# Copying the first half's MLP sums out of their banks with ScalarE, and a signal per bank at the end

## The chip, the cores and the metric

The kernel runs on one NeuronCore of one Trainium2 chip. The metric is the device time of one execution in microseconds (us), the median of several runs. A profile of one execution is at hand beside the times. In it PE is the TensorE matmul row, PEld its weight loads, DVE is VectorE, ACT ScalarE, POOL GpSimd, SP SyncE; SPq is the queue on which SyncE issues DMAs.

## The reference

A network of two layers on 1024 tokens of 256 channels. Each layer is an attention-like part and a feed-forward part, each with its own layer norm, shift, scale and gate. Layer 0 has a state-space mixer and a mixture of 64 experts, layer 1 a sliding-window attention and a dense MLP of width 2048 whose weights come as 4-bit codes with scales. The change touches only the last step, the MLP of layer 1 and its residual:

```
gate = einsum('th,nh->tn', xt, Wg)
up   = einsum('th,nh->tn', xt, Wu)
gelu = tanh(0.797885 * (gate + 0.044715 * gate**3)) * gate * 0.5 + gate * 0.5
out  = einsum('tn,hn->th', gelu * up, Wd)
x    = x + gb * out          # gb: one value per channel
```

## The kernel before

The whole program is written by hand with one instruction stream per engine and semaphores between them. Tokens are 8 tiles of 128 (T = 8), channels 256 (DM), the MLP width 16 blocks of 128 (NT = 16).

**The MLP loop.** It has 32 steps, n = 0 to 31. The first 16 work on tokens 0 to 511 (half 0), the last 16 on tokens 512 to 1023 (half 1); within a half each step takes one block of the width. In step n TensorE does the gate and up products (L1869, 12 matmuls of 512 columns, since each product is made of three with operands split in a high and a low part) into banks 2(n%3) and 2(n%3)+1, and signals `mgu_mm`. ScalarE applies Gelu to the gate bank (L844, signal `gl_ready`), VectorE multiplies by the up bank (L1291), rounds the product to its high part (L1240) and subtracts to get the low part (L1293, signal `it_ready`). TensorE runs one step ahead: it issues the gate and up products of step n and then `mlp_down(n - 1)`, the down projection of the step before (L1845, 12 matmuls of 256 columns), which waits for `it_ready`. The down projection adds into banks 6 and 7 over the 16 steps of a half; each bank holds the sums of two token tiles, side by side. After its 12 matmuls it signals `dn_mm`.

**The end of a half.** After step 15 and after step 31 VectorE waits for the half's last down projection (`dn_mm` at n + 1, L1300). It then takes the half's four tiles one after the other: L1305 multiplies the bank's 256 columns by the gate row `mod[1][:, 5, :]` into the scratch tile `tmp2`, L1306 adds that to `x` and signals `fin_ready`. L1306 waits for L1305 (`link` adds a signal and a wait on VectorE itself), and L1305 of the next tile waits for the L1306 before it, since `tmp2` is one buffer. TensorE's first down projection of half 1, `mlp_down(16)`, waits for `fin_ready` at 4 (L1840), as it overwrites banks 6 and 7. SyncE waits for `fin_ready` at t + 1 and stores tile t, for t = 0 to 7 (L360, L361), and then for all stores.

```
if n % NT == NT - 1:
    half = n // NT
    dve.wait_ge(dn_mm, n + 1)
    for i in range(4):
        t = 4 * half + i
        if t >= 1:
            dve.wait_ge(fin_ready, t)
        link(dve.tensor_tensor(tmp2, bank[6 + i // 2][...], mod[1][:, 5, :], ALU.mult))
        dve.tensor_tensor(x[:, t, :], x[:, t, :], tmp2, ALU.add).then_inc(fin_ready, 1)
```

**Order on the engines.** Each engine runs its stream in order. On VectorE the tiles of half 0 stand between the products of step 15 and those of step 16. On ScalarE nothing stands between the Gelus of this stretch. GpSimd's last work of the loop, splitting weights for block 15, comes before step 15 is over. Before the loop ScalarE's function table for Gelu is loaded by hand, once (L839).

Of the kernel before, what the change touches and what calls it, by code (L numbers as in the profile page):

```python
# [8 lines left out]
def adaln_two_layers(nc, x_in, w_in, w_out, gate_w, wgu, wd, wmod, ccol, cols, rows, sinks, rope, consts,  # L9
# [6 lines left out]
    ALU = mybir.AluOpType  # L16
    ACT = mybir.ActivationFunctionType
# [4 lines left out]
    DM = x_in.shape[1]  # L22
# [9 lines left out]
    with ctx:  # L32
        def sem(name):
            return ctx.enter_context(nc.semaphore(name))
# [5 lines left out]
        bank = [ctx.enter_context(nc.psum_tensor(f"bank{i}", [P, 512], f32)) for i in range(8)]  # L40

        def at(offset, *dims, parts=P):

            n = int(np.prod(dims))
            assert offset + n <= ARENA, (offset, dims)
            v = arena[0:parts, offset:offset + n]
            if len(dims) == 2:
                v = v.rearrange("p (a b) -> p a b", b=dims[1])
            elif len(dims) == 3:
                v = v.rearrange("p (a b c) -> p a b c", b=dims[1], c=dims[2])  # L50
            return v
# [5 lines left out]
        def under(v, n):  # L57

            return v.unsqueeze(1).to_broadcast([v.shape[0], n, v.shape[1]])
# [7 lines left out]
        x = at(0, T, DM)  # L67
        h = at(2048, T, DM)
        mod = [at(4096, 6, DM), at(5632, 6, DM)]
# [26 lines left out]
        A0 = 10560  # L96
# [94 lines left out]
        tmp2 = at(A0 + 11008, DM)  # L191
# [3 lines left out]
        NT = MLP // P  # L195
# [48 lines left out]
        w12_mm, w12_ready, out_mm, mom4_ready, mom4_rstd = map(  # L244
            sem, ["w12_mm", "w12_ready", "out_mm", "mom4_ready", "mom4_rstd"])

        gl = [at(D0 + 512 * i, 512) for i in range(3)]
        it = [at(D0 + 1536 + 512 * i, 512) for i in range(3)]

# [21 lines left out]
        def rounded(v):  # L271
# [10 lines left out]
        h4_ready, h4T_mm, h4T_ready, mgu_mm, gl_ready, it_ready, dn_mm, fin_ready, out_stored = map(  # L282
            sem, ["h4_ready", "h4T_mm", "h4T_ready", "mgu_mm", "gl_ready", "it_ready", "dn_mm", "fin_ready", "out_stored"])
# [165 lines left out]
        def _(act):  # L449
# [27 lines left out]
            for s in range(T + 2):  # L477
# [3 lines left out]
                if 1 <= s <= T:  # L481
                    t = s - 1
# [4 lines left out]
                if s >= 2:  # L487
                    t = s - 2
# [4 lines left out]
                    for j in range(2):  # L493
                        ins = act.activation(junk[:, j, :], bank[t % 2][:, j * N:(j + 1) * N], ACT.Square,
                                             accum_out=ss[:, t, j:j + 1])
# [40 lines left out]
            for s in range(T + 2):  # L536
# [5 lines left out]
                if 1 <= s < T:  # L542
# [3 lines left out]
                    for i in range(H):  # L546
                        ins = act.activation(yo_s[:, i * HD:(i + 1) * HD], bank[4][:, i * HD:(i + 1) * HD], ACT.Copy, scale=ecs[:, s, i:i + 1])
                    ins.then_inc(yo_ready, 1)
                if 0 <= s - 2:
                    t = s - 2  # L550
# [6 lines left out]
                if 0 <= s - 1 < T:  # L557
                    t = s - 1
# [281 lines left out]
            for n in range(2 * NT):  # L840
                act.wait_ge(mgu_mm, n + 1)
                if n >= 3:
                    act.wait_ge(it_ready, n - 2)
                act.activation(gl[n % 3], bank[2 * (n % 3)][:, :], ACT.Gelu_apprx_tanh).then_inc(gl_ready, 1)  # L844
                if n == 1:
                    act.wait_ge(h4T_mm, T)
                    shifted_rows(T - 1, 2, bank[4]).then_inc(h4T_ready, 1)
        @block.vector
        def _(dve):
            chained = [0]  # L850

            def link(ins):

                chained[0] += 1
                ins.then_inc(dve_chain, 1)
                dve.wait_ge(dve_chain, chained[0])
# [16 lines left out]
            for t in range(T):  # L873
                ins = moments(x[:, t, :], t, mv[0])
# [55 lines left out]
            for q in range(T // 2):  # L930
                dve.wait_ge(bcT_mm, q + 1)
                both = bank[2][:, :].rearrange("p (t a b) -> p a t b", a=2, b=P)
# [4 lines left out]
            for i in range(2):  # L937
                for j in (1, 4):
                    if i or j == 4:
                        dve.tensor_scalar(mod[i][:, j, :], mod[i][:, j, :], 1.0, None, ALU.add)  # L940
                    g, a = mod[i][:, j + 1, :], gabs[:, j // 4, :]
# [3 lines left out]
                    ins = dve.scalar_tensor_tensor(g, g, -1.0, a, ALU.add, ALU.mult)  # L945
# [64 lines left out]
            for s in range(T + 3):  # L1010
# [5 lines left out]
                if 0 <= s - 2 < T:  # L1016
                    t = s - 2
# [25 lines left out]
                if 0 <= s - 1 < T:  # L1043
                    t = s - 1
# [242 lines left out]
            for n in range(2 * NT):  # L1287
                dve.wait_ge(gl_ready, n + 1)
                if n >= 3:
                    dve.wait_ge(dn_mm, n - 2)  # L1290
                link(dve.tensor_tensor(it[n % 3], gl[n % 3], bank[2 * (n % 3) + 1][:, :], ALU.mult))  # L1291
                link(high(it_hi[n % 3], it[n % 3]))
                dve.tensor_tensor(rounded(it[n % 3]), it[n % 3], rounded(it_hi[n % 3]), ALU.subtract).then_inc(it_ready, 1)  # L1293
                if n + 3 < NT:
                    weights_high(n + 3)
                if n == 8:
                    split_rows(4, 4)
                if n % NT == NT - 1:
                    half = n // NT
                    dve.wait_ge(dn_mm, n + 1)  # L1300
                    for i in range(4):
                        t = 4 * half + i
                        if t >= 1:
                            dve.wait_ge(fin_ready, t)
                        link(dve.tensor_tensor(tmp2, bank[6 + i // 2][:, (i % 2) * DM:(i % 2 + 1) * DM], mod[1][:, 5, :], ALU.mult))  # L1305
                        dve.tensor_tensor(x[:, t, :], x[:, t, :], tmp2, ALU.add).then_inc(fin_ready, 1)  # L1306
        @block.tensor
        def _(pe):
            def modulation(n):
# [17 lines left out]
            for s in range(T + 1):  # L1327
                if s < T:
# [3 lines left out]
                    for j in range(KC):  # L1332
                        ins = pe.transpose(bank[6 + s % 2][:, j * P:(j + 1) * P], un[:, s, j * P:(j + 1) * P], ident)
                    ins.then_inc(rowsT_mm, 1)
                if s >= 1:
                    t = s - 1
# [36 lines left out]
            for q in range(T // 2):  # L1373
# [3 lines left out]
                for i in range(2):  # L1377
                    pe.transpose(bank[2][:, 2 * i * P:(2 * i + 1) * P], bn[:, 2 * q + i, :], ident)
                    ins = pe.transpose(bank[2][:, (2 * i + 1) * P:(2 * i + 2) * P], bc[:, 2 * q + i, N:2 * N], ident)
# [14 lines left out]
            for i, row in enumerate((3, 4)):  # L1394
                for j in range(KC):
                    ins = pe.transpose(bank[4][:, (2 * i + j) * P:(2 * i + j + 1) * P], mod[0][:, row, j * P:(j + 1) * P], ident)
# [17 lines left out]
            for s in range(T + 3):  # L1414
# [27 lines left out]
                if 0 <= s - 2 < T:  # L1442
                    t = s - 2
                    pe.wait_ge(h2_ready, t + 1)
                    pe.wait_ge(yT_ready, t + 1)
                    for j in range(KC):
                        ins = pe.transpose(bank[6][:, j * P:(j + 1) * P], h[:, t, j * P:(j + 1) * P], ident)
                    ins.then_inc(rowsT_mm, 1)
                if 0 <= s - 3:
                    t = s - 3  # L1450
# [10 lines left out]
                if s < T:  # L1461
                    pe.wait_ge(M_ready, s + 1)
                    for i in range(H):
                        ins = pe.matmul(bank[3][:, i * HD:(i + 1) * HD], Lm[:, s % 2, i * P:(i + 1) * P], xs[:, s, i * HD:(i + 1) * HD],  # L1464
                                 start=False, stop=True, skip_group_check=True)
                    ins.then_inc(Yd_mm, 1)
                if 0 <= s - 1 < T:
                    t = s - 1
# [3 lines left out]
                    for j in range(4):  # L1472
                        ins = pe.transpose(bank[6][:, j * P:(j + 1) * P], zs[:, t, j * P:(j + 1) * P], ident)
                    ins.then_inc(yT_mm, 1)
                if 0 <= s - 2 < T:
                    t = s - 2
# [14 lines left out]
                if 0 <= s - 1 < T:  # L1491
                    t = s - 1
# [343 lines left out]
            def mlp_down(n):  # L1836
                half, i = n // NT, n % NT
                pe.wait_ge(it_ready, n + 1)
                if i == 0 and half == 1:
                    pe.wait_ge(fin_ready, 4)  # L1840
                for j in range(4):

                    hi, lo = (v[n % 3][:, j * P:(j + 1) * P] for v in (it_hi, it))
                    for k, (l, r) in enumerate(((hi, dn_hi[i]), (hi, wdn_s[:, i, :]), (lo, dn_hi[i]))):
                        ins = pe.matmul(bank[6 + j // 2][:, (j % 2) * DM:(j % 2 + 1) * DM], rounded(l), rounded(r),  # L1845
                                 start=i == 0 and j % 2 == 0 and k == 0, stop=i == NT - 1 and k == 2, skip_group_check=True)
                ins.then_inc(dn_mm, 1)

            for n in range(2 * NT):
                half, i = n // NT, n % NT  # L1850
# [87 lines left out]
```

## Time and profile before

| | us |
|---|---|
| three runs | 672.9, 673.79, 674.56 |
| median | 673.79 |
| span of the profiled execution, first to last instruction | 669.9 |
| median less that span | 3.89 |
| TensorE busy in the span | 585.9 |
| VectorE busy | 467.2 |
| ScalarE busy | 316.7 |

The profiled execution has no device time of its own beside its span; the span leaves out what lies before the first and after the last instruction, so it is compared with other spans, and a difference of spans is carried over to the median. "Idle before" in brackets is the time for which the engine had nothing to do before an instruction, with what ended it.

### The profile page before, as it was taken

What the parts mean: (1) busy time and instruction counts of PE and PEld (TensorE: products, weight loads), DVE (VectorE), ACT (ScalarE), POOL (GpSimd) and SP (SyncE); (2) the same over time, 40 slices, a digit from 0 to 9 for tenths busy, and PEclk for the clock granted to TensorE, in tenths of its full rate; (3) what the DMA queues carried; (4) which work ended last, traced back from release to release, by engine and by line L of the source; (5) the groups of instructions that cost most, each with busy time, mean ns of one, the idle gap of its engine ahead of it and who ended that gap; (6) DMA issues with size and microseconds to landing.
All of it is one profiled execution on the core that took longest, in us unless ns stands there. A gap on an engine that the chain in (4) does not pass through costs nothing.

```text
span 669.9 us, 10108 instructions
## 1 busy us (share of the span) xinstructions
PE 585.9 (87%) x3395; PEld 454.9 (68%) x3408; DVE 467.2 (70%) x999; ACT 316.7 (47%) x967; POOL 164.8 (25%) x228
## 2 busy tenths in 40 slices
PE   2899799978997999594669999999998899989995
PEld 0554466667886888382557777778776788878884
DVE  5847768777999998536886898798555557653444
ACT  1764366642322333203599999999975311111110
POOL 1124801020100010167744214000004356400000
PEclk9899899998998999686779999999999999999999
DMA  8200150300365999933335145000000000000000
GB/s 304 104 1 0 36 162 16 106 1 2 116 187 151 289 287 288 343 90 96 93 62 60 29 41 64 1 1 0 1 1 1 0 1 1 1 31 2 1 1 31
DMA packets 23362, 50.33 MB, mean 75 GB/s; under 512 B 5520, under 2 KB 8720, under 8 KB 22800
## 3 DMA queue, kind: packets, MB, share of 16 engines
q1 hardware_dynamic: 18960, 37.10, 17.9%
q0 software_dynamic: 4352, 12.59, 9.2%
q8 instruction: 28, 0.46, 0.3%
q14 instruction: 22, 0.18, 0.1%
HBM read 44.43 MB, written 5.24 MB: 74 GB/s over the span
## 4 chain that ended last, share of the span: by engine, by line
PE 56%; DVE 20%; ACT 14%; issue 5%; DMA 4%; SPq 1%; ACTq 0%; DVEq 0%
PE bank L1869 13%; PE bank L1845 7%; ACT arena L738 4%; PE bank L1320 3%; DVE spot L1055 3%; PE bank L1499 3%; PE bank L1515 3%; PE bank L1578 2%; PE bank L1688 2%; PE bank L1743 2%; PE bank L1464 2%; DMA arena<-in_w 2%; ACT arena L520 2%; ACT arena L709 1%; PE bank L1629 1%
## 5 line engine op out<-in xcount | busy, mean ns | idle before, releaser
L844 ACT ACTIVATE arena<-bank 128x512 f32<-128x512 f32 x32 | 19.2, 599 | 115.8 <-PE bank L1869 115.8
L1291 DVE TENSOR_TENSOR arena<-arena,bank 128x512 f32<-128x512 f32 x32 | 22.0, 687 | 60.4 <-ACT arena L844 60.4
L1515 PE MATMUL bank<-spot,h_hi 128*128 128x256 f32 x224 | 56.5, 292 | 5.8 <-DVE spot L1055 5.7
L446 POOL TENSOR_TENSOR low<-arena,gu_hi 128x128 fp32r<-128x128 f32 x56 | 26.0, 495 | 124.1 <-DVE dn_hi L1240 124.1
L1515 PE MATMUL bank<-spot,h 128*128 128x256 f32 x224 | 54.9, 285 | 0.0
L1515 PEld LDWEIGHTS bank<-spot,h_hi 128*128 128x128 f32 x224 | 43.2, 193 | 11.5 <-DVE spot L1055 11.1
L1869 PE MATMUL bank<-h_hi,low 128*128 128x512 f32 x128 | 50.4, 393 | 0.0
L1869 PE MATMUL bank<-h_hi,gu_hi 128*128 128x512 f32 x112 | 44.7, 399 | 1.8 <-issue 0.9
L1869 PE MATMUL bank<-h_low,gu_hi 128*128 128x512 f32 x112 | 44.4, 396 | 0.0
L429 POOL DMA_INDIRECT arena<-expert_out,arena x32 | 32.7, 1022 | 46.0 <-DVE arena L1147 23.1
L575 ACT ACTIVATE arena<-bank,arena 128x256 f32<-128x256 f32 x32 | 16.3, 560 | 58.5 <-PE bank L1515 55.2
L1515 PEld LDWEIGHTS bank<-spot,h 128*128 128x128 f32 x224 | 43.2, 193 | 0.0
L1845 PE MATMUL bank<-dn_hi,it_hi 128*128 128x256 f32 x128 | 36.8, 288 | 3.9 <-DVE it_low L1293 3.9
L409 POOL DMA_DIRECT2D expert_out<-arena x16 | 11.9, 746 | 109.2 <-ACT arena L588 109.2
L434 POOL DMA_INDIRECT arena<-expert_out,arena x32 | 35.0, 1094 | 9.8 <-issue 9.4
L1320 PE MATMUL bank<-arena 128*128 128x512 f32 (+1 forms) x96 | 37.4, 541 | 0.0
L1845 PE MATMUL bank<-dn_hi,it_low 128*128 128x256 f32 x128 | 36.7, 286 | 0.0
L1845 PE MATMUL bank<-low,it_hi 128*128 128x256 f32 x128 | 36.6, 286 | 0.0
L460 ACT ACTIVATE arena<-arena 128x1 f32<-128x1 f32 (+2 forms) x42 | 13.5, 320 | 46.4 <-DVE arena L1158 26.2
L1055 DVE TENSOR_TENSOR spot<-arena 128x512 fp32r<-128x512 f32 x56 | 34.9, 685 | 0.7 <-PE bank L1401 0.6
L738 ACT ACTIVATE arena<-bank,arena 128x128 f32<-128x128 f32 x64 | 28.2, 461 | 4.4 <-DVE arena L1211 4.4
L1845 PEld LDWEIGHTS bank<-dn_hi,it_hi 128*128 128x128 f32 x128 | 24.7, 193 | 6.0 <-DVE it_low L1293 4.8
(322 smaller groups left out, 1662.2 us busy)
## 6 DMA issues: line engine op xcount, KB each, us to landing
arena<-in_wgu SPq DMA_DIRECT2D x32, 384.0 KB, 4.2
arena<-in_wd SPq DMA_DIRECT2D x32, 192.0 KB, 5.2
expert_out<-arena POOLq DMA_DIRECT2D x16, 256.0 KB, 5.4
arena<-in_w SPq DMA_DIRECT2D x1, 2048.0 KB, 10.1
arena<-in_wmod SPq DMA_DIRECT2D x1, 1536.0 KB, 14.6
arena<-in_w_in SPq DMA_DIRECT2D x1, 1288.0 KB, 8.5
arena<-in_x SPq DMA_DIRECT2D x1, 1024.0 KB, 5.4
arena<-in_wmod SPq DMA_DIRECT2D x1, 1024.0 KB, 11.5
```

Of the source, the lines that this page charges most:

```text
L429: pool.indirect_dma_start(gath[t % 2][:, k, :], None, yex, bass.IndirectOffsetOnAxis(gather8[:, t, k:k + 1], 0), bounds_check=SLOTS - 1, o ...
L434: pool.indirect_dma_start(gath[t % 2][:, k, :], None, yex, bass.IndirectOffsetOnAxis(gather8[:, t, k:k + 1], 0), bounds_check=SLOTS - 1, o ...
L446: pool.tensor_tensor(rounded(w[:, j, cols]), w[:, j, cols], rounded(gu_hi[i][:, a, j]), ALU.subtract)
L738: act.activation(Pb[0][:, i, :], o[:, (i % 4) * P:(i % 4 + 1) * P], ACT.Exp, scale=rx[t % 2][:, 0 + i:0 + i + 1], bias=mx[0][:, i:i + 1], ...
L844: act.activation(gl[n % 3], bank[2 * (n % 3)][:, :], ACT.Gelu_apprx_tanh).then_inc(gl_ready, 1)
L1055: ins = dve.tensor_tensor(rounded(spot[g % 2][:, :, CAP * i:CAP * (i + 1)]), over(negpos[:, :, 4 * g + i], CAP), under(minus_c, T), ALU.is ...
L1291: link(dve.tensor_tensor(it[n % 3], gl[n % 3], bank[2 * (n % 3) + 1][:, :], ALU.mult))
L1320: ins = pe.matmul(o[:, 0:hi - lo], uT[:, j, t * P:(t + 1) * P], w_in_s[:, j, lo:hi], start=j == 0, stop=j == KC - 1)
L1499: ins = pe.matmul(bank[7][:, 0:DM], yT[:, t % 2, j * P:(j + 1) * P], w_out_s[:, j, :], start=j == 0, stop=j == 3)
L1515: ins = pe.matmul(bank[g % 2][:, 2 * P * j:2 * P * (j + 1)], rounded(part[:, j * P:(j + 1) * P]), rounded(spot[g % 2][:, t, :]), start=t = ...
L1845: ins = pe.matmul(bank[6 + j // 2][:, (j % 2) * DM:(j % 2 + 1) * DM], rounded(l), rounded(r), start=i == 0 and j % 2 == 0 and k == 0, stop ...
L1869: ins = pe.matmul(bank[2 * (n % 3) + a][:, :], rounded(l), rounded(r), start=j == 0 and k == 0, stop=j == 1 and k == 2)
```

## The change

It does four things.

1. ScalarE, after the Gelu of step 16, waits for `dn_mm` at 16 and copies bank 6 and bank 7 whole (128x512 each, function Copy) to a new buffer `half_out` of four tiles in the arena, with a signal `half_copied` each.
2. TensorE's `mlp_down(16)` waits for `half_copied` at 2 in place of `fin_ready` at 4.
3. VectorE no longer takes the four tiles of half 0 after step 15. It takes one in each of steps 17, 18, 19 and 20, after that step's three instructions, from `half_out`: one multiplication in place and one addition to `x`.
4. At the end the last down projection signals `last_mm` after its first six matmuls (bank 6 complete) and after its last six (bank 7), and `dn_mm` no more. VectorE waits per bank, multiplies the bank's 512 columns in one instruction with the gate row repeated (stride 0 in the outer dimension) into `half_out`, and adds the two tiles to `x` with two instructions that don't wait for each other.

```diff
+        half_out = at(A0 + 8192, 4, DM)
+        half_copied, last_mm = sem("half_copied"), sem("last_mm")
...
                 act.activation(gl[n % 3], bank[2 * (n % 3)][:, :], ACT.Gelu_apprx_tanh).then_inc(gl_ready, 1)
+                if n == NT:
+                    act.wait_ge(dn_mm, NT)
+                    for i in range(2):
+                        act.activation(half_out[:, 2 * i:2 * i + 2, :].rearrange("p a b -> p (a b)"), bank[6 + i][:, :],
+                                       ACT.Copy).then_inc(half_copied, 1)
...
-                if n % NT == NT - 1:
-                    half = n // NT
-                    dve.wait_ge(dn_mm, n + 1)
-                    for i in range(4):
-                        t = 4 * half + i
-                        if t >= 1:
-                            dve.wait_ge(fin_ready, t)
-                        link(dve.tensor_tensor(tmp2, bank[6 + i // 2][:, (i % 2) * DM:(i % 2 + 1) * DM], mod[1][:, 5, :], ALU.mult))
-                        dve.tensor_tensor(x[:, t, :], x[:, t, :], tmp2, ALU.add).then_inc(fin_ready, 1)
+                if NT + 1 <= n < NT + 5:
+                    t = n - NT - 1
+                    dve.wait_ge(half_copied, t // 2 + 1)
+                    link(dve.tensor_tensor(half_out[:, t, :], half_out[:, t, :], mod[1][:, 5, :], ALU.mult))
+                    dve.tensor_tensor(x[:, t, :], x[:, t, :], half_out[:, t, :], ALU.add).then_inc(fin_ready, 1)
+            for i in range(2):
+                dve.wait_ge(last_mm, i + 1)
+                both = half_out[:, 2 * i:2 * i + 2, :]
+                link(dve.tensor_tensor(both, bank[6 + i][:, :].rearrange("p (a b) -> p a b", b=DM), under(mod[1][:, 5, :], 2), ALU.mult))
+                for t in range(4 + 2 * i, 6 + 2 * i):
+                    dve.tensor_tensor(x[:, t, :], x[:, t, :], half_out[:, t - 4, :], ALU.add).then_inc(fin_ready, 1)
...
                 if i == 0 and half == 1:
-                    pe.wait_ge(fin_ready, 4)
+                    pe.wait_ge(half_copied, 2)
...
-                ins.then_inc(dn_mm, 1)
+                    if n == 2 * NT - 1 and j % 2 == 1:
+                        ins.then_inc(last_mm, 1)
+                if n < 2 * NT - 1:
+                    ins.then_inc(dn_mm, 1)
```

## Rows read from the trace of the kernel before

**Rows 1.** The page: span and the engines' busy time.

```profile
span 669.9 us, 10108 instructions
PE 585.9 (87%) x3395; PEld 454.9 (68%) x3408; DVE 467.2 (70%) x999; ACT 316.7 (47%) x967; POOL 164.8 (25%) x228
```

**Rows 2.** The chain that ended last, around the half's end: start, us, what.

```profile
592.34 1.45 PE bank L1845 x12
...
593.82 0.44 DVE arena L1305
...
599.29 2.63 PE bank L1845 x12
601.91 3.36 PE bank L1869 x12
```

**Rows 3.** Timeline of ScalarE, 586 to 612: Gelu of steps 16 to 19.

```profile
592.38 0.60 ACT L844 ACTIVATE arena<-bank 128x512 f32<-128x512 f32 x1 [3.58 <-PE bank L1869]
596.56 0.60 ACT L844 ACTIVATE arena<-bank 128x512 f32<-128x512 f32 x1 [3.58 <-PE bank L1869]
605.32 0.60 ACT L844 ACTIVATE arena<-bank 128x512 f32<-128x512 f32 x1 [8.16 <-PE bank L1869]
609.50 0.60 ACT L844 ACTIVATE arena<-bank 128x512 f32<-128x512 f32 x1 [3.58 <-PE bank L1869]
```

**Rows 4.** Timeline of TensorE: where it rests between the halves.

```profile
599.29 0.39 PE L1845 MATMUL bank<-dn_hi,it_hi 128*128 128x256 f32 x1 [2.77 <-DVE it_low L1293]
```

**Rows 5.** Busy time in stretches: length, engines' us (instructions), granted clock, DMA share, GB/s.

```profile
270.00:280.00 10.00, 6.70 (x34) 3.28 (x34) 7.01 (x15) 1.88 (x4) 0.73 (x1) 0.60 1.03 364
280.00:290.00 10.00, 7.35 (x23) 5.95 (x24) 1.00 (x4) 1.29 (x2) 3.26 (x8) 0.55 0.63 197
...
350.00:590.00 240.00, 231.71 (x1331) 185.86 (x1337) 168.14 (x347) 160.46 (x505) 65.79 (x104) 1.00 0.13 14
...
599.30:603.00 3.70, 3.70 (x16) 3.41 (x17) 1.65 (x3) 0.00 (x0) 0.00 (x0) 0.55 0.00 0
```

**Rows 6.** Timeline of VectorE: tile work behind step 15, later a plain step.

```profile
597.03 0.42 DVE L1306 TENSOR_TENSOR arena<-arena 128x256 f32<-128x256 f32 x1
597.37 0.68 DVE L1291 TENSOR_TENSOR arena<-arena,bank 128x512 f32<-128x512 f32 x1
...
610.13 0.69 DVE L1291 TENSOR_TENSOR arena<-arena,bank 128x512 f32<-128x512 f32 x1 [2.30 <-ACT arena L844]
610.85 0.43 DVE L1240 CAST it_hi<-arena 128x512 fp32r<-128x512 f32 x1
611.31 0.69 DVE L1293 TENSOR_TENSOR it_low<-arena,it_hi 128x512 fp32r<-128x512 f32 x1
```

**Rows 7.** ScalarE in time: two copies in a row, and the table load.

```profile
512.01 1.09 ACT L778 ACTIVATE arena<-bank 128x512 f32<-128x512 f32 x2 [2.07 <-PE bank L1743]
...
522.04 1.28 ACT L839 ACT_TABLE_LOAD   x1
```

**Rows 8.** The line L1136: a bank times a repeated row, 512 columns.

```profile
L1136 DVE TENSOR_TENSOR arena<-bank,arena x8: 691/692/692, 288.4 to 300.9; 128x512 f32<-128x512 f32 x8
```

**Rows 9.** Timeline of the end, all engines, from the last down projection on.

```profile
662.91 0.28 PE L1845 MATMUL bank<-dn_hi,it_low 128*128 128x256 f32 x1
...
663.63 0.28 PE L1845 MATMUL bank<-dn_hi,it_low 128*128 128x256 f32 x1
663.95 0.42 DVE L1305 TENSOR_TENSOR arena<-bank,arena 128x256 f32<-128x256 f32 x1 [1.78 <-PE bank L1845]
664.40 0.42 DVE L1306 TENSOR_TENSOR arena<-arena 128x256 f32<-128x256 f32 x1
...
667.15 0.42 DVE L1306 TENSOR_TENSOR arena<-arena 128x256 f32<-128x256 f32 x1
```

**Rows 10.** The line of the stores, L361.

```profile
L361 SPq DMA_DIRECT2D out<-arena x8: 332/332/358, 594.7 to 667.6; - x8
...
DMA to landing us min/median/max: 1.7/1.7/1.7
```

## The prediction

> **What bounds the kernel now.** I read the page first: TensorE is busy for 585.9 us of a span of 669.9, VectorE for 467.2, ScalarE for 316.7 [rows 1]. Such shares are means over many stages, and the change touches one, so the question is what the MLP loop waits for in the two places where it is edited.
>
> The chain of waits answers that. Through the loop it lies on TensorE: 12 matmuls of L1869, 12 of L1845, again and again. A step takes 609.50 - 605.32 = 4.18 us, read from one Gelu to the next [rows 3]. Between the halves the chain leaves TensorE: after the last down projection of half 0 (592.34 + 1.45 = 593.79) it goes to VectorE at 593.82, through four tiles and the three instructions of step 16, and is back on TensorE at 599.29 [rows 2]. In the timeline TensorE rests for 2.77 us before that matmul [rows 4]. A rest costs more here than its length. From 599.3 to 603.0 the granted clock is 0.55, near the lower level of 1.2 GHz, where it was 1.00, the level of 2.4 GHz, from 350 to 590 [rows 5]. In the chain the 12 down matmuls then take 2.63 us against 1.45 half a step earlier [rows 2].
>
> The whole cost is seen best in the Gelu starts, as ScalarE only follows TensorE there: 592.38, 596.56 (4.18 apart), then 605.32, which is 8.76 later [rows 3]. So the boundary costs 8.76 - 4.18 = **4.58 us**: 2.77 of rest and 1.81 of slow clock behind it.
>
> The second place is the end. The last down projection starts its last matmul at 663.63, VectorE begins at 663.95 and runs eight instructions in a row, the last from 667.15 to 667.57 [rows 9]. The last store is issued at 667.6 and lands 1.7 us later [rows 10]; the span ends at 669.9.
>
> **Part 1: the boundary.** Removed from VectorE's stream between steps 15 and 16 are eight instructions, 593.82 to about 597.4. What TensorE's `mlp_down(16)` then waits for is the later of two things, and it is free for it at about 596.5: the down projection of the step before began at 592.34 in the chain [rows 2] as the Gelu began at 592.38, and the next Gelu begins at 596.56 [rows 3].
>
> (a) `it_ready` of step 16. The Gelu of step 16 ends at 592.38 + 0.60 = 592.98 [rows 3]. VectorE is free then, having finished step 15 long before. Its three instructions take from 610.13 to 612.00 = 1.87 us in a plain step [rows 6]. So `it_ready` comes at about 593.0 + 1.9 = 594.9, 1.6 us early.
>
> (b) the two copies. ScalarE is idle from 592.98 and starts at 593.82, when `dn_mm` comes. The trace has no such copy in this stretch, but two copies of the same form (bank to arena, 128x512) in a row took 1.09 us at 512.01 [rows 7]. So `half_copied` is 2 at 594.9, also 1.6 us early. Bounds: nothing less than one such copy, 0.6; at most, if each needed a function table and then Gelu its own again, two loads of 1.28 us [rows 7] around them. The first would push `half_copied` to 596.2, still in time; the second ends at 597.5 and puts the Gelu of step 17, due at 596.56 and queued behind it, about 0.9 late. The step has 4.18 - 0.60 - 1.87 = 1.7 us to spare between a Gelu's start and TensorE's need of its product, so that would cost nothing as well. I take 1.09 and no load.
>
> Neither holds TensorE. It goes on without a rest, so the clock has no reason to fall: from 350 to 590 it stayed at 1.00 with TensorE busy for 231.7 of 240 us [rows 5]. Gain: 4.58 us. If the cover of 1.6 us were gone, each us of further delay would cost that us, and the clock's 1.8 once a rest comes near today's.
>
> **Part 2: the four tiles in steps 17 to 20.** Each step gains two VectorE instructions behind its own three: 0.45 + 0.42 = 0.87 us by the pair at 663.95 [rows 9]. VectorE then works 1.87 + 0.87 = 2.74 us of 4.18. Its own three end about 2.5 us after the Gelu starts (605.32 + 4.18 = 609.50 to 612.00), the tile at about 3.4, and the next Gelu ends at 4.8. It is hidden, by 1.4 us of idle VectorE; with that cover gone it would delay `it_ready`, which has 1.7 us of slack itself. The weight rounding of `weights_high` isn't there in half 1. The four stores of half 0, 0.33 us of issue each on an otherwise idle queue [rows 10], move to 599 to 613 and nobody waits for them until the end. Cost: 0.
>
> **Part 3: the end.** The sum, on the trace's own clock.
> - Start: bank 6 is complete after 6 of the 12 matmuls. The sixth starts at 662.91, the twelfth at 663.63 [rows 9]. VectorE starts 0.72 earlier: 663.95 becomes 663.23.
> - Multiplication of a bank with the repeated row: L1136 has exactly this form and takes 0.692 us [rows 8], as does L1291 without the repetition, 0.69, with 0.72 from its start to that of the instruction that waits for it [rows 6].
> - Two additions of 256 columns, 0.42 us each. The old chain has 0.45 from one start to the next, as each waits for the one before (663.95 to 664.40) [rows 9]. Without a wait the next starts earlier: L1306 at 597.03 takes 0.42, and L1291 starts at 597.37, 0.34 later [rows 6].
> - So: 663.23 mult, +0.72 add, +0.34 add, +0.34 mult (bank 7 has been complete since 663.9), +0.72 add, +0.34 add at 665.69, which ends at 666.11. The old end is 667.57.
>
> Gain: 667.57 - 666.11 = **1.46 us**, of which 0.72 is the earlier start and 0.74 the shorter row. Bounds: with starts 0.45 apart everywhere the row ends at 666.45, a gain of 1.1. The upper end is this sum itself. The stores: an issue takes 0.33 us and two additions now end 0.34 apart, so the last issue may slip by some hundredths; 0. The split signal `last_mm` adds one signal on TensorE; 0.
>
> One term needs weighing. VectorE starts an instruction 0.34 us after the start of one that takes 0.42 [rows 6]. The Trainium skill, "VectorE: DVE Perf Modes", section "The DRAIN you can't avoid", says that the pipe empties after each operation and that leaving out semaphores between operations gives nothing back. By that the three shortened gaps fall away and the end gains 1.1, not 1.46; the trace does not agree, at the one place shown.
>
> **Sum.** 4.58 + 1.46 = 6.04 us. The span goes from 669.9 to 663.9. The median of the runs stands 3.89 above the profiled span; nothing outside the span changes, so 673.79 - 6.04 = **667.75 us**, 0.9% less.
>
> **Rivals.**
> - *The clock's part is not in every run.* The 1.81 us hang on how the clock fell in one execution. If it didn't fall in the run that gives the median, the boundary costs 2.77 and the gain is 2.77 + 1.46 = 4.23: 669.6 us. Against: the drop here is plain (0.55), and from 270 to 290 it is at 0.60 and 0.55 where TensorE rests too [rows 5]. Chance 0.14.
> - *VectorE's additions don't overlap.* All starts behind an addition at the end are 0.45 apart. 667.57 - 666.45 = 1.12, and 673.79 - 4.58 - 1.12 = 668.1. For it: it is how all eight of the old chain look, though those do wait. Against: the pair at 597.03 [rows 6]. Chance 0.14. The rule of the Trainium skill named above would have it so.
> - *A wait takes the place of the one removed.* If the copies started late or took three times as long, `half_copied` would come after 596.5 and TensorE would rest again. What would stay is between nothing and 4.58. Should VectorE's order or ScalarE's bring the whole boundary back, only the end's gain is left, 672.3: no measurable difference. Against: both feeders are 1.6 us early. Chance 0.04.
> - *Slower: the clock falls in the longer run of matmuls.* The rest between the halves is gone, and TensorE works through both halves without one. If it were then held at the lower level for as long as from 270 to 290 [rows 5], 20 us, it would lose half of that, 10 us: 667.75 + 10 = 677.8. It decides from a stretch of 16 us (a loss of 8.1) on. Against: 240 us with the clock at 1.00 and TensorE nearly always busy, 350 to 590 [rows 5]. Chance 0.02.
>
> **The numbers.** The forecast has 0.66. About 0.3% (2.0 us) is what a measurement of this kernel can tell from no change. The forecast and the first two rivals all lie beyond it: faster 0.94. The new wait gives no difference: 0.04. Slower 0.02. For the range I take the scatter of the three runs, 672.9 to 674.56, about 0.8 us to either side: below, 667.75 less 0.8 and a little for a step saved elsewhere, 666.7; above, the rival without the clock's part and half the scatter, 670.1. The new wait in full and the slow clock are left out.
>
> **What would show it right or wrong** in the profile after: Gelu starts 4.18 us apart across the boundary; no rest of TensorE before `mlp_down(16)` and a granted clock of 1.00 from 596 to 603; two Copy instructions of some 0.6 us beginning where the down projection ends, done before TensorE's gate and up products of step 17; pairs of 0.42 us on VectorE in steps 17 to 20 with Gelu starts unmoved; at the end the first multiplication 0.72 us before the last down matmul's end, and additions 0.34 apart. A rest at the boundary, a gap above 4.2 between two Gelu starts, or a clock below 1.00 in half 1 would make the prediction wrong.

## The result and the profile after

The changed kernel takes 666.91 us, the median of four runs (664.67 to 667.13), against 674.17 for four runs of the kernel before: a ratio of 0.9903 with a 95% interval of 0.9874 to 0.9931. (The ratio is an estimate of its own and not the quotient of the two medians, which is 0.9892.) A second comparison, 6 runs against 17, gave 667.03 against 672.92, 5.9 us less: a ratio of 0.9908 (0.9890 to 0.9927), by which the gain is between 4.9 and 7.4 us. The forecast was 6.04 us and 667.75.

| | before | after |
|---|---|---|
| span of the profiled execution, us | 669.9 | 665.3 |
| first Gelu of the loop starts at | 524.57 | 525.88 |
| Gelu of step 16 starts at | 592.38 | 593.69 |
| Gelu of step 17 to that of step 18 | 8.76 | 4.18 |
| last Gelu's start to last addition's end | 7.92 | 6.46 |
| last addition's end to the span's end | 2.33 | 2.45 |

**The boundary.** The timeline of ScalarE after the change, which answers to [rows 3]:

```profile
589.50 0.60 ACT L846 ACTIVATE arena<-bank 128x512 f32<-128x512 f32 x1 [3.64 <-PE bank L1881]
593.69 0.60 ACT L846 ACTIVATE arena<-bank 128x512 f32<-128x512 f32 x1 [3.58 <-PE bank L1881]
595.12 1.09 ACT L850 ACTIVATE arena<-bank 128x512 f32<-128x512 f32 x2 [0.83 <-PE bank L1854]
597.87 0.60 ACT L846 ACTIVATE arena<-bank 128x512 f32<-128x512 f32 x1 [1.66 <-PE bank L1881]
602.05 0.60 ACT L846 ACTIVATE arena<-bank 128x512 f32<-128x512 f32 x1 [3.58 <-PE bank L1881]
```

The two copies (L850) begin when the last down projection of half 0 is done, and take 1.09 us. ScalarE then waits 1.66 us for TensorE, as it had waited before: the copies lie in its idle time. The Gelu starts are 4.18 us apart throughout.

The timeline of TensorE in the same place, which answers to [rows 4]:

```profile
597.44 0.39 PE L1881 MATMUL bank<-h_hi,low 128*128 128x512 f32 x1
597.67 0.28 PE L1854 MATMUL bank<-dn_hi,it_hi 128*128 128x256 f32 x1
597.78 0.28 PE L1854 MATMUL bank<-low,it_hi 128*128 128x256 f32 x1
```

`mlp_down(16)` starts at 597.67, 0.23 us after the start of the matmul ahead of it, the distance at which these matmuls of 512 columns follow each other here; the copies had ended at 596.21. No rest is noted in brackets. And the busy time in stretches, which answers to [rows 5]; the last but two numbers are the granted clock:

```profile
590.00:606.00 16.00, 16.00 (x92) 14.07 (x91) 8.76 (x16) 2.99 (x6) 0.00 (x0) 1.00 0.03 10
606.00:657.00 51.00, 51.00 (x296) 45.08 (x295) 23.23 (x40) 7.79 (x13) 0.00 (x0) 1.00 0.03 9
```

TensorE is busy without a gap and its clock stays at 1.00, the 2.4 GHz level, over the boundary and to the end of the loop.

**The tiles of half 0**, in the timeline of VectorE, step 17:

```profile
598.50 0.69 DVE L1298 TENSOR_TENSOR arena<-arena,bank 128x512 f32<-128x512 f32 x1 [2.30 <-ACT arena L846]
599.22 0.43 DVE L1247 CAST it_hi<-arena 128x512 fp32r<-128x512 f32 x1
599.68 0.69 DVE L1300 TENSOR_TENSOR it_low<-arena,it_hi 128x512 fp32r<-128x512 f32 x1
600.29 0.42 DVE L1308 TENSOR_TENSOR arena<-arena 128x256 f32<-128x256 f32 x1
600.75 0.43 DVE L1309 TENSOR_TENSOR arena<-arena 128x256 f32<-128x256 f32 x1
602.68 0.69 DVE L1298 TENSOR_TENSOR arena<-arena,bank 128x512 f32<-128x512 f32 x1 [1.50 <-ACT arena L846]
```

The pair of L1308 and L1309 ends at 601.18, and VectorE is idle for another 1.50 us before the next product.

**The end**, in the timeline of all engines, which answers to [rows 9]:

```profile
659.65 0.28 PE L1854 MATMUL bank<-dn_hi,it_low 128*128 128x256 f32 x1
...
659.97 0.69 DVE L1313 TENSOR_TENSOR arena<-bank,arena 128x512 f32<-128x512 f32 x1 [1.07 <-PE bank L1854]
...
660.36 0.28 PE L1854 MATMUL bank<-dn_hi,it_low 128*128 128x256 f32 x1
660.69 0.76 DVE L1315 TENSOR_TENSOR arena<-arena 128x256 f32<-128x256 f32 x2
661.14 2.20 SPq L363 DMA_DIRECT2D out<-arena  x4
661.37 0.68 DVE L1313 TENSOR_TENSOR arena<-bank,arena 128x512 f32<-128x512 f32 x1
662.09 0.76 DVE L1315 TENSOR_TENSOR arena<-arena 128x256 f32<-128x256 f32 x2
```

VectorE starts on bank 6 right behind the sixth matmul, which starts at 659.65, 0.71 us ahead of the twelfth (660.36). Two additions of 0.42 take 0.76 together: the second starts 0.34 after the first. The row ends at 662.85.

Within the traces, from the Gelu of step 16 to the span's end, it is 669.9 - 592.38 = 77.52 us before and 665.3 - 593.69 = 71.61 after: 5.91 less. The spans differ by 4.6 only, as the profiled execution after came to the Gelu of step 16 1.31 us later, through code that the change doesn't touch. The 0.13 us that 5.91 lacks to 6.04 are the last row of the table: 2.45 in place of 2.33.

### The profile page after: what moved, and what is told of

Its sections match the earlier page's. It is cut to its first block, busy times and chain, and to the rows that moved or that the text cites. A ratio compares the mean times of both kernels' runs of the same rounds, so it can differ in the third digit from the quotient of the medians.

```text
span 665.3 us, 10120 instructions
## 1 busy us (share of the span) xinstructions
PE 584.6 (88%) x3408; PEld 453.8 (68%) x3408; DVE 466.1 (70%) x997; ACT 317.7 (48%) x969; POOL 164.7 (25%) x228
## 4 chain that ended last, share of the span: by engine, by line
PE 53%; DVE 20%; ACT 14%; issue 5%; DMA 4%; SPq 3%; DVEq 0%; ACTq 0%
PE bank L1881 13%; PE bank L1854 7%; ACT arena L740 4%; PE bank L1329 3%; DVE spot L1062 3%; PE bank L1508 3%; PE bank L1587 2%; PE bank L1473 2%; PE bank L1752 2%; PE bank L1697 2%; DMA arena<-in_w 2%; SPq L328 2%; ACT arena L522 2%; ACT arena L711 1%; ACT arena L765 1%
## 5 line engine op out<-in xcount | busy, mean ns | idle before, releaser
L1152 DVE SCALAR_TENSOR_TENSOR arena<-arena 128x256 f32<-128x256 f32 x56 | 27.2, 486 | 2.0
```

Source lines behind the costliest of these rows:

```text
L1152: link(dve.scalar_tensor_tensor(g[:, 0, :], g[:, k, :], w8[:, t, k:k + 1], g[:, 0, :], ALU.mult, ALU.add))
```

## The experiments

All distances below are read from the Gelu starts. A boundary without cost shows 8.36 us from the Gelu of step 16 to that of step 18; before it is 12.94, which is 4.58 more. "The end" is from the last Gelu's start to the last addition's end. The kernels with two more copies, with one wait, with four buffers and with waits behind the additions ran once each, so that only distances in their traces are used, not their times.

**One part at a time.** First the changed kernel with the old end (eight instructions, one buffer, one signal).

```diff
-            for i in range(2):
-                dve.wait_ge(last_mm, i + 1)
...
+                if n == 2 * NT - 1:
+                    half = n // NT
+                    dve.wait_ge(dn_mm, n + 1)
+                    for i in range(4):
...
```

> Theory: the boundary costs 4.58 us and the end is a separate 1.46. With the boundary's part alone the Gelu starts stay 4.18 us apart (4.58 less than before at that place), the end from the last Gelu's start to the last addition's end stays 7.92 us, and the median falls by about 4.6. Rival (the gain comes from more than the two places, since the medians fell by 7.3 and the sum was 6.04): the median falls by 5.5 or more with the same two distances.

Measured: 667.81 us against 672.58 (7 and 26 runs), ratio 0.9928 (0.9902 to 0.9954), so 4.8 us; by the interval the gain is between 3.1 and 6.6 us. The boundary cost nothing, the end took 7.92. The rival asked for 5.5 or more: the estimate is against it, the interval alone doesn't exclude it.

Then the kernel before with the new end alone.

```diff
-                if n % NT == NT - 1:
+                if n == NT - 1:
...
+            for i in range(2):
+                dve.wait_ge(last_mm, i + 1)
...
```

> Theory: with the end's part alone the boundary still costs 4.58 us (Gelu starts 8.76 apart) and the end takes 6.46 us in place of 7.92; the median falls by about 1.4. Rival (parts are not independent, or something outside both places moved): the median falls by 2.5 or more, or by nothing.

Measured: 670.84 us against 672.58 (12 and 26 runs), ratio 0.9975 (0.9958 to 0.9993), so 1.7 us. From Gelu 17 to Gelu 18 it is 8.79, the end 6.46. In the traces the two parts are independent: each takes its own distance and leaves the other's within 0.03 us. In the times 4.8 and 1.7 add up to 6.5, where both together gave 5.9 and, in the first comparison, 7.3; these differ by no more than the runs scatter.

**What TensorE waits for.** In the kernel before the tiles of half 0 were moved behind step 16's own three instructions; nothing else was touched.

```diff
-                if n % NT == NT - 1:
-                    half = n // NT
-                    dve.wait_ge(dn_mm, n + 1)
+                if n in (NT, 2 * NT - 1):
+                    half = n // NT - (n == NT)
+                    dve.wait_ge(dn_mm, NT * (half + 1))
```

> The kernel before, with the four tiles of half 0 moved behind step 16's own three instructions on VectorE, no copies. Theory: TensorE waits for the later of two feeders, so it still waits for the tiles; these now run from 594.9 to 598.5 on the clock of the trace before, and the rest is 2.0 us in place of 2.77. Cost of the boundary 2.0 if the clock stays, up to 3.8 if it falls; gain on before 0.8 to 2.6. Rival (the products of step 16 behind the tiles are the whole wait): the rest vanishes and the gain is 4.6.

The timeline of TensorE and, under it, the busy time in stretches of this kernel:

```profile
601.12 0.36 PE L1845 MATMUL bank<-dn_hi,it_hi 128*128 128x256 f32 x1 [2.06 <-DVE arena L1306]
```

```profile
600.00:602.00 2.00, 0.88 (x7) 0.91 (x8) 1.90 (x5) 0.00 (x0) 0.00 (x0) 1.00 0.46 155
602.00:604.00 2.00, 2.00 (x10) 1.80 (x9) 0.73 (x2) 0.00 (x0) 0.00 (x0) 0.60 0.12 42
604.00:606.00 2.00, 2.00 (x6) 1.51 (x5) 0.00 (x0) 0.00 (x0) 0.00 (x0) 0.55 0.00 0
```

TensorE still rests, now 2.06 us, and what ends the rest is the addition L1306, the tiles themselves, no longer the products of step 16. The clock falls to 0.60 and 0.55 behind it, and Gelu 17 to Gelu 18 takes 8.05 us: the boundary costs 3.87, 0.7 less than before. The median is 669.58 against 672.58, ratio 0.9971 (0.9950 to 0.9993), which is 1 to 2 us better than this trace accounts for. The profiled execution is one of the slowest of its ten (673.37; seven are below 670.4). Whether the clock fell in the others too was not seen. So a change of VectorE's order alone does not free TensorE, as it then waits for the tiles themselves. The other half, a new wait with the old order, was not run; the trace before shows what would be left, as there the products of step 16 (L1293) end the rest [rows 4].

**How much cover the copies have.** The changed kernel with k more copies of bank 6, each waited for, ahead of the two; k is 2, 4 and 7.

```diff
                     act.wait_ge(dn_mm, NT)
+                    for _ in range(k):
+                        link(act.activation(half_out[:, 0:2, :].rearrange("p a b -> p (a b)"), bank[6][:, :], ACT.Copy))
                     for i in range(2):
```

> The changed kernel with two more copies of bank 6, each waited for, ahead of the two. They delay the signal to TensorE by 2 times 0.62 us, inside the cover of 1.6 us. Theory: Gelu starts of steps 17 and 18 stay 4.18 apart and the clock stays at 1.00. Rival (the copies are near to limiting, or disturb TensorE's writes): a distance above 4.2.

Measured, k = 2: 4.18 from Gelu 16 to 17, 4.20 from 17 to 18. The 1.2 us vanish in the cover; 0.02 us remain.

> Four more copies: the signal comes 2.5 us later, 0.9 us after the cover is gone. Theory: TensorE rests 0.7 to 0.9 us and the clock stays at 1.00, so the distance of the Gelus of steps 17 and 18 grows by the rest alone, to about 5.0; time 0.9 above the changed kernel. Rival (any rest brings the clock down): a granted clock near 0.55 for some us and a distance above 6.

> Seven more copies: the signal comes 4.3 us later, and TensorE rests 2.7 us, as long as before, with nothing of VectorE's old work there. Theory (the clock's part of 1.81 us belongs to the rest, whoever causes it): from the Gelu of step 16 to that of step 18 it takes 8.36 + 4.6 = 12.9 us, with a granted clock near 0.55 behind the rest; the whole gain of the boundary is gone. Rival (the slow clock before had another cause): 8.36 + 2.7 = 11.1 us and a clock of 1.00.

The rests and the stretches behind them, first with four more copies:

```profile
598.99 0.39 PE L1883 MATMUL bank<-h_hi,low 128*128 128x512 f32 x1
600.42 0.36 PE L1856 MATMUL bank<-dn_hi,it_hi 128*128 128x256 f32 x1 [1.04 <-ACT arena L852]
...
601.92 0.40 PE L1883 MATMUL bank<-h_hi,gu_hi 128*128 128x512 f32 x1
...
604.67 0.28 PE L1856 MATMUL bank<-dn_hi,it_hi 128*128 128x256 f32 x1
```

```profile
600.00:602.00 2.00, 1.58 (x13) 1.61 (x14) 1.13 (x3) 0.77 (x2) 0.00 (x0) 1.00 0.01 4
602.00:604.00 2.00, 2.00 (x11) 1.62 (x10) 1.43 (x3) 0.00 (x0) 0.00 (x0) 1.00 0.00 0
```

and with seven more:

```profile
601.63 0.36 PE L1856 MATMUL bank<-dn_hi,it_hi 128*128 128x256 f32 x1 [2.93 <-ACT arena L852]
```

```profile
602.00:604.00 2.00, 2.00 (x12) 2.00 (x12) 1.93 (x4) 0.00 (x0) 0.00 (x0) 0.53 0.00 0
604.00:606.00 2.00, 2.00 (x7) 1.60 (x7) 0.64 (x2) 0.00 (x0) 0.00 (x0) 0.62 0.19 65
```

Put beside the kernel before and the one with moved tiles:

| TensorE's rest at the boundary | granted clock behind it | boundary costs | of it beyond the rest |
|---|---|---|---|
| none (after) | 1.00 | 0 | 0 |
| 1.04 (four more copies) | 1.00 | 1.28 | 0.24 |
| 2.06 (tiles moved) | 0.60, 0.55 | 3.87 | 1.81 |
| 2.77 (before) | 0.55 | 4.58 | 1.81 |
| 2.93 (seven more copies) | 0.53, 0.62 | 4.70 | 1.77 |

With seven more copies ScalarE causes the rest and VectorE has none of its old work there, and the cost is that of before: 672.51 us against 672.89, ratio 1.0002 (0.9979 to 1.0025), 0.4 us below before, where the end's 1.46 less the 0.12 by which the boundary costs more would give 1.3; that is within the scatter. With four it is 668.79 us, ratio 0.9928 (0.9905 to 0.9951). Its rest was expected at 0.7 to 0.9 us and is 1.04, as the cover is 1.46 us and not 1.6. The slow clock belongs to the rest, whoever causes it.

Not all of the last column is the slow clock, as the 0.24 us at a clock of 1.00 show. The matmul ahead of the rest started at 598.99, so `mlp_down(16)` was due 0.23 us later, at 599.22, and starts 1.20 late; the rest of 1.04 is counted only from that matmul's end, 0.39 behind its start. The 12 matmuls of the down projection then take 601.92 - 600.42 = 1.50 us, against 1.43 in the changed kernel (593.49 to 594.92), and the 12 behind them 2.75, as there. In the kernel before:

```profile
596.13 0.39 PE L1869 MATMUL bank<-h_hi,low 128*128 128x512 f32 x1
599.29 0.39 PE L1845 MATMUL bank<-dn_hi,it_hi 128*128 128x256 f32 x1 [2.77 <-DVE it_low L1293]
...
601.71 0.63 PE L1869 MATMUL bank<-h_hi,gu_hi 128*128 128x512 f32 x1
...
605.12 0.28 PE L1845 MATMUL bank<-dn_hi,it_hi 128*128 128x256 f32 x1
```

There it was due at 596.36 and is 2.93 late, the down projection takes 2.42 and the 12 matmuls behind it 3.41: 2.93 + 0.99 + 0.66 = 4.58. So about 3.0 us of the 4.58 come with the rest itself and 1.6 with the clock.

**The terms of the end.** The changed kernel with the old row of eight behind the new signal, in place of its own six instructions:

```diff
...
+            for i in range(4):
+                t = 4 + i
+                dve.wait_ge(last_mm, i // 2 + 1)
+                dve.wait_ge(fin_ready, t)
+                link(dve.tensor_tensor(tmp2, bank[6 + i // 2][...], mod[1][:, 5, :], ALU.mult))
+                dve.tensor_tensor(x[:, t, :], x[:, t, :], tmp2, ALU.add).then_inc(fin_ready, 1)
```

> The changed kernel with the signal per bank, but the old row of eight instructions at the end. Theory: VectorE starts 0.72 us earlier and nothing else is shorter, so from the last Gelu's start to the last addition's end it is 7.92 - 0.72 = 7.20 us, against 6.46 changed. Rival (the signal is worth nothing, the row is all): 7.92. Rival (the row is worth nothing): 6.46.

Measured: the end is 7.41 us, none of the three values; 667.48 us against 672.58, ratio 0.9921 (0.9895 to 0.9947). Its row of VectorE shows why:

```profile
659.77 0.42 DVE L1314 TENSOR_TENSOR arena<-bank,arena 128x256 f32<-128x256 f32 x1 [1.07 <-PE bank L1854]
660.23 0.42 DVE L1315 TENSOR_TENSOR arena<-arena 128x256 f32<-128x256 f32 x1
660.76 0.42 DVE L1314 TENSOR_TENSOR arena<-bank,arena 128x256 f32<-128x256 f32 x1
661.22 0.42 DVE L1315 TENSOR_TENSOR arena<-arena 128x256 f32<-128x256 f32 x1
```

A multiplication starts 0.53 after the addition ahead of it (660.23 to 660.76) where it was 0.46 before. My edit had put two waits in front of each. The next kernel gives the second and fourth multiplication one wait only:

```diff
-                dve.wait_ge(last_mm, i // 2 + 1)
-                dve.wait_ge(fin_ready, t)
+                if i % 2 == 0:
+                    dve.wait_ge(last_mm, i // 2 + 1)
+                if i:
+                    dve.wait_ge(fin_ready, t)
```

> The kernel with the old row at the end and the signal per bank gave 7.41 us from the last Gelu to the last addition, not 7.20. There each of the four multiplications stood behind two waits, one of them long fulfilled, and started 0.53 us after the addition before it instead of 0.46. Here the second and the fourth have one wait, as before, and only the third has two. Theory (each further wait costs about 0.07): 7.26 us. Rival (something else stretched the row): 7.41.

Measured: 7.28. The gap of 0.53 is left only where two waits stand.

Then a buffer per tile, so that no multiplication waits for an addition:

```diff
-                if i:
-                    dve.wait_ge(fin_ready, t)
-                link(dve.tensor_tensor(tmp2, bank[6 + i // 2][...], mod[1][:, 5, :], ALU.mult))
-                dve.tensor_tensor(x[:, t, :], x[:, t, :], tmp2, ALU.add).then_inc(fin_ready, 1)
+                link(dve.tensor_tensor(half_out[:, i, :], bank[6 + i // 2][...], mod[1][:, 5, :], ALU.mult))
+                dve.tensor_tensor(x[:, t, :], x[:, t, :], half_out[:, i, :], ALU.add).then_inc(fin_ready, 1)
```

> Eight instructions at the end as before, with the signal per bank, but each tile has its own buffer, so no multiplication waits for the addition before it. Theory: three gaps of 0.46 become 0.34, so the row ends 0.36 earlier than with one buffer: 6.82 to 6.86 us from the last Gelu's start to the last addition's end; the rest of the changed kernel's 6.46 is then the multiplication for two tiles. Rival (the waits are free, the merging is all): 7.20.

Measured: 6.85. And the other way round, a wait behind each addition of the changed kernel:

```diff
                     dve.tensor_tensor(x[:, t, :], x[:, t, :], half_out[:, t - 4, :], ALU.add).then_inc(fin_ready, 1)
+                    dve.wait_ge(fin_ready, t + 1)
```

> The changed kernel with a wait behind each of the last four additions. Theory (an instruction without a wait starts 0.34 us after an addition's start, with a wait 0.45): three gaps grow by 0.11 to 0.12, and from the last Gelu's start to the last addition's end it is 6.80 us against 6.46. Rival (waits on VectorE cost nothing): 6.46.

Measured: 6.84 us. So each wait on the instruction just ahead costs 0.12 to 0.13 us. The end's 1.46 us are: about 0.7 the earlier start (7.92 to 7.28, plus 0.07 for the one doubled wait), 0.36 the missing waits (an estimated 7.21, which is 7.28 less the 0.07, to 6.85), 0.39 the multiplication for two tiles (6.85 to 6.46).

**A shorter end.** The changed kernel, with its last step in two halves of 256 tokens, the last down projection begun on the high part, and two of the last four additions on GpSimd.

```diff
+                if n == 2 * NT - 1:
+                    for c in (slice(0, 256), slice(256, 512)):
...
+            pool.wait_ge(gated, 1)
+            for t in (4, 5):
+                pool.tensor_tensor(x[:, t, :], x[:, t, :], half_out[:, t - 4, :], ALU.add).then_inc(fin_pool, 1)
```

> The changed kernel with a shorter end: in the last step Gelu and the three instructions of VectorE go in two halves of 256 tokens, the last down projection starts with the products of the high part and takes bank 6 first, VectorE does both multiplications and then tiles 6 and 7, and GpSimd adds tiles 4 and 5. Theory: the first multiplication starts 0.9 us earlier, and the row behind it is 2.1 to 2.3 us in place of 2.88: 4.9 to 5.1 us from the last Gelu's start to the end of the last addition, so about 1.4 us less time than the changed kernel. Rival (the end is then bound by the queue of the stores, or GpSimd's additions take over 1 us beside VectorE's): 5.8 or more.

> The changed kernel once more, beside the one with the shorter end. Theory: 6.0 us below the kernel before, a ratio of 0.991, Gelu starts 4.18 apart over the boundary and 6.46 us at the end, whatever the time at which the loop begins. Rival (the 7.3 us between the first medians is the change's effect): a ratio of 0.989 or less.

Measured: 669.95 us, 2.9 more than the changed kernel beside it (667.03), and still below before: ratios 0.9962 (0.9946 to 0.9979) and 0.9908 (0.9890 to 0.9927). The changed kernel's own trace shows 4.18 and 6.46 again, with a first Gelu at 527.90, so the distances don't depend on where the loop begins. The ratio agrees with the sum; the 7.3 us of the first medians, a ratio of 0.989, lie at the very edge of its interval. In the kernel with the shorter end the first multiplication comes at 659.13, 2.66 after the last Gelu's start in place of 3.58: 0.9 earlier, as expected. The timeline of all engines behind that:

```profile
660.57 0.98 POOL L454 TENSOR_TENSOR arena<-arena 128x256 f32<-128x256 f32 x1
660.89 0.95 DVE L1334 TENSOR_TENSOR arena<-arena 128x256 f32<-128x256 f32 x1
```

An addition of VectorE takes 0.95 us beside one of GpSimd where it takes 0.42 alone, and the end is 5.37 us, not 4.9 to 5.1. The addition of VectorE ahead of it, begun at 660.55, 0.02 before GpSimd's, still took 0.42. The Trainium skill, "SBUF — State Buffer", section "Who interferes with whom", has one cause for such a thing, a pair of ports that the two engines hold in turn and exclusively; the duration here agrees with it. But 5.37 is still 1.1 less than 6.46. Of these, 0.7 reach the stores: they are in at 664.1, 7.6 us after the last Gelu's start, against 8.3 in the changed kernel (664.7). The rest of the time is lost behind that, in the line of the instructions that end the program on each engine, of which DRAIN is one:

```profile
L32 POOLq DRAIN  x1: 8330/8330/8330, 659.9 to 659.9; - x1
...
L32 SPq COMPARE_BRANCH  x1: 33/33/33, 664.1 to 664.1; - x1
...
L32 SPq EVENT_SEMAPHORE  x1: 17/17/17, 668.4 to 668.4; - x1
```

SyncE has all its stores at 664.1, but GpSimd's closing DRAIN runs from 659.9 to 668.2, and the last instruction of every other engine starts only behind it, at 668.4. The DRAIN's time has GpSimd's two additions in it, which end at 661.55: it ends 6.7 us after them. In the changed kernel the same line reads:

```profile
L32 POOLq DRAIN  x1: 9080/9080/9080, 580.2 to 580.2; - x1
```

There it takes 9.1 us, and ends as well 6.7 us after GpSimd's last work (582.65), but hidden under the loop. Neither the theory nor the rival foresaw it. A version with halves and without GpSimd was not tried.

## Why the prediction was right, and where it wasn't

- **The boundary, 4.58 us.** Right to the hundredth in the trace (8.76 to 4.18), and 4.8 us in the runs with that part alone. The two feeders were early by 1.46 us (copies done at 596.21, needed at 597.67), where I had 1.6: I counted the step from 592.34 in the chain, but in the timeline TensorE's row of down matmuls starts at 592.18. The split into 2.77 of rest and 1.81 of slow clock was off by 0.24 us, as shown above; it is nearer 3.0 and 1.6, with the same sum. That the slow clock comes from the rest is shown by the kernel with seven more copies. The price of lost cover, "that us, and the clock's 1.8 once a rest comes near today's", held but for these 0.24. One sign was wrong as written: the copies (595.12 to 596.21) were not done before the gate and up products of step 17, which had begun at 594.92, but ran beside them; what counts is that they end before `mlp_down(16)`.
- **The tiles in steps 17 to 20, 0 us.** Right: Gelu starts at 597.87, 602.05 and on are 4.18 apart with the pairs in place.
- **The end, 1.46 us.** Right for VectorE's row, 7.92 to 6.46, start, durations and gaps. The Trainium skill, "VectorE: DVE Perf Modes", section "The DRAIN you can't avoid", says that chaining without semaphores gives nothing back; by that the gain would be about 1.1. With the waits put back the end is 6.84, so the trace does not agree with that. The same section also says that a next instruction which isn't held starts earlier, which the prediction left out; with that the starts 0.34 apart agree. What missed by a little is "the last issue may slip by some hundredths; 0": from the last addition to the span's end it is now 2.45 us, before 2.33. The slip is not what was feared: the last issue still starts right behind the last addition (662.9, 662.85). But it takes 0.43 us where the last before took 0.33, which is 0.10 of the 0.12; why it does was not traced.
- **The step that failed: "The median of the runs stands 3.89 above the profiled span; nothing outside the span changes."** In the later runs whose span is known the time is 1.6 to 1.7 us above the span, the profiled execution after included (666.92 and 665.3); only with the shorter end it is 1.8 to 1.9. So the span of 669.9 belongs to an execution of about 671.5 (an estimate), one of the quicker ones, and the 3.89 was 1.6 and a good deal of scatter. The gain stands on differences inside the loop and did not suffer from it. But the range took its scatter, 0.8 us to either side, from three runs; 26 runs of the kernel before lay between 668.54 and 674.95. The 666.91 lie inside the range by 0.2 us only, and that is partly luck: the 673.79 from which the sum was taken is about 1 us above the later medians of the kernel before (672.58 to 672.92), and in the same sum these give 666.5 to 666.9, on both sides of its lower bound of 666.7.
- **The rivals.** Additions that don't overlap: refuted (6.84 against 6.46). A new wait: refuted, two more copies still cost 0.02. A slow clock in the longer run of matmuls: none, 1.00 from 590 to 657. The clock's part not in every run: the three profiled executions with a rest of 2 us or more (2.06, 2.77, 2.93) all had it, which speaks against this rival. So do the timed runs: without the clock's part the gain would be 4.23 us, or 4.5 with the split put right, and by the intervals it is at least 4.7 in the first comparison and 4.9 in the second. For single runs it isn't settled, and the ten with a rest of 2.06 leave it open for that kernel.
- **Where the scatter comes from.** The first Gelu of the loop starts between 524.57 and 527.90 in the profiled executions, all by the same code. From there on, the same work takes 63.6 us from the first Gelu to the sixteenth, in every one. In the 524 us ahead the granted clock differs between the executions (from 0.90 to 1.00 in the first 50 us, from 0.83 to 0.90 between 250 and 300), but not in the order of their first Gelus. What it is that moves by 3 us stays open.

## What to carry to other kernels

A rest of TensorE should be priced by the distance between two recurring instructions on either side of it, not by its length: here 2.8 us of rest cost 4.6, and 1.0 us of rest 1.3. If an accumulator must be emptied before TensorE may go on, let an idle engine copy it out whole and do the arithmetic later, in steps with slack. And at the very end of a program what counts is each engine's own end, its closing instructions with it: GpSimd, long done here, should not have been given one last small piece.

## What was not expected of the hardware

- GpSimd's DRAIN at the program's end takes 8.3 to 9.1 us and ends 6.6 to 6.7 us after GpSimd's last work, in three traces; in the changed kernel VectorE's takes 0.8 and ScalarE's 0.6, and they end within 0.1 us of these engines' last work. With GpSimd's last work from 659.9 to 661.55 it set the end at 668.4.
- An addition of VectorE (128x256, both operands in SBUF) begun during one of GpSimd took 0.95 us, and 0.42 alone.
- A second wait in front of a VectorE instruction costs 0.07 us though its semaphore has long been set; a wait on the instruction just ahead costs 0.12.
- A rest of 1.04 us left TensorE's clock at 1.00, rests of 2.06, 2.77 and 2.93 us brought it to 0.53 to 0.62 behind them. The 1.04 us cost 0.24 beyond themselves at the full clock.
